# One level of Strassen products in the expert stage of a decoder layer, with the low-rank weights folded in the first stretch

## The diff under test

Three parts.

First, the expert stage uses one level of Strassen's scheme (the form with seven products and shared sums). Tokens go in two pairs of batches; an expert on a pair is a unit, and a unit has two input rounds (gate and up, half of the hidden width each) and one output round, 48 rounds in all. Each round does 7 block products, in the order 1, 5, 6, 2, 7, 3, 4, on two banks each, into four bank pairs A, D, E, C. Between the products, ScalarE copies a partial sum from one bank pair to another, or to SBUF, and TensorE then accumulates upon the copy. VectorE adds the saved parts, and from them makes the hidden values and their sums; GpSimd makes the sums of weight slices and the low halves of hidden values and of token sums ("differences").

```diff
+STEPS = [(m, x) for m in (1, 5, 6, 2, 7, 3, 4) for x in range(2)]
+COPIES = [(name, x) for name in ("D", "s5", "s2", "C") for x in range(2)]
+BANK = {"A": 0, "D": 2, "E": 4, "C": 6}
+PART = {1: "A", 5: "E", 6: "A", 2: "D", 7: "A", 3: "E", 4: "C"}
...
+            for r, (kind, n, f) in enumerate(C_ROUNDS):
+                for m, x in STEPS:
+                    if m in (1, 5):
+                        wait_free(pe, r, PART[m], x)
+                    elif m in (6, 2):
+                        pe.wait_ge(c_copied, copied(r, "D", x))
+                    elif m == 7:
+                        pe.wait_ge(c_copied, copied(r, "s2", x))
+                    elif m == 3:
+                        pe.wait_ge(c_copied, copied(r, "s5", x))
+                    else:
+                        pe.wait_ge(c_copied, copied(r, "C", x))
...
+                        if m == 5 and x == 0 and n < PAIRS and f == 0:
+                            pe.wait_ge(xs_lo, 2 * p + 2)
+                        mm = product(banks[:, bank, :], lambda h, i: w16[x][:, f, h, W_BLK[m], i],
+                                     lambda h, i: xc[:, p, h, X_BLK[m], i], 2, first, True)
...
+                        for t in range(2):
+                            ts = slice((2 * x + t) * P, (2 * x + t + 1) * P)
+                            mm = product(banks[:, bank, t * 256:(t + 1) * 256], lambda h, i: mid16[:, (2 * n + i) % 3, h, M_BLK[m], ts],
+                                         lambda h, i: wd16[:, h, D_BLK[m], i], 2, first and t == 0, t == 1)
...
+            def copy(r, name, x):
+                m, part = {"D": (1, "A"), "s5": (5, "E"), "s2": (6, "A"), "C": (7, "A")}[name]
+                act.wait_ge(c_mm, after(r, m, x))
...
+                scaled(dst, banks[:, c_bank(part, x), :], 1.0).then_inc(c_copied, 1)
...
+            def differences(p, k):
+                for j, blk in enumerate((0, 2, 3, 1)):
+                    nc.gpsimd.tensor_tensor(xsum[:, j], xc[:, p, 0, blk, k], xc[:, p, 1, blk, k], ALU.add).then_inc(xs_step, 1)
...
+                nc.gpsimd.tensor_tensor(xc[:, p, 1, 4:8, k], xsum[:, :, :], xc[:, p, 0, 4:8, k], ALU.subtract).then_inc(xs_lo, 1)
```

```diff
+            for u in A_START_PE:
+                if u[0] == "turn":
+                    turn_factor(u[1])
+                elif u[0] == "fold":
+                    low_rank(u[1])
+                else:
+                    at = next_part(A_PE, A_NEXT).index(u)
+                    heads(next_part(A_PE, A_NEXT), None, 0, [], at, at + 1)
+            at = next_part(A_PE, A_NEXT).index(("cat0", 0))
+            pe.wait_ge(lora_added, 24)
+            heads(next_part(A_PE, A_NEXT), None, 0, [], at)
...
+            def add_product(n):
+                dve.wait_ge(wf_loaded[n], 16)
+                for t in range(4):
+                    dve.wait_ge(lora_mm, 4 * n + t + 1)
+                    stt(out=w_raw[n][:, t], in0=banks[:, t, :], scalar=1.0 / (SW * SW), in1=w_raw[n][:, t],
+                        op0=ALU.mult, op1=ALU.add).then_inc(lora_added, 1)
...
+            dve.wait_ge(cat_stored, 16)
+            dve.wait_ge(fold_stored, 5 * 16)
             heads(own_part(A_DVE, ("res", "ln")), 0, 1)
```

```diff
-            with pe.Fori(0, B - 1) as b:
+            for b in range(B - 1):
                 cross(B_BODY_PE, b, b + 1, B_BODY_PE)
```

More of the change, by code:

```diff
@@ L133 @@
 """)
+B_THIRD_ACT = steps("""
+    aT.0 cT.0 cT.1 cT.2 cT.3 A.0 top.2 aT.1 A.1 xT.0 top.3 A.2 aT.2 aT.3 xT.1 A.3 ln.0 sc.0 sc.1 xT.2 xT.3 x2.0
+    x2.1 xs.0 first.0 CW.0 sc.2 CW.1 first.1 x2.2 CW.2 CW.3 x2.3 sc.3
+""")
+B_LAST_ACT = steps("""
+    aT.0 ws.0 aT.1 xs.1 w.0 top.2 top.3 ws.1 aT.2 aT.3 w.1 ws.2 w.2 ln.0 ws.3 x2.0 x2.1 x2.2 x2.3 w.3
+""")
 B_BODY_DVE = steps("""
@@ L169, in bank_before, with rounds @@
     return None, False
[L173 to L194, removed]
+PAIRS = B // 2
+UNITS = E * PAIRS
+def rounds():
+    yield "in", 0, 0
+    yield "in", 0, 1
+    for n in range(1, UNITS):
+        yield "in", n, 0
+        yield "out", n - 1, None
+        yield "in", n, 1
+    yield "out", UNITS - 1, None
+C_ROUNDS = list(rounds())
+C_AT = {u: r for r, u in enumerate(C_ROUNDS)}
+STEPS = [(m, x) for m in (1, 5, 6, 2, 7, 3, 4) for x in range(2)]
+STEP = {s: k for k, s in enumerate(STEPS)}
+COPIES = [(name, x) for name in ("D", "s5", "s2", "C") for x in range(2)]
+COPY = {c: k for k, c in enumerate(COPIES)}
+BANK = {"A": 0, "D": 2, "E": 4, "C": 6}
+PART = {1: "A", 5: "E", 6: "A", 2: "D", 7: "A", 3: "E", 4: "C"}
+W_BLK = {1: 0, 2: 1, 4: 2, 5: 3, 6: 4, 7: 5, 3: 6}
+X_BLK = {1: 0, 2: 1, 3: 3, 5: 4, 7: 5, 6: 6, 4: 7}
+M_BLK = {1: 0, 2: 1, 4: 2, 5: 3, 6: 4, 7: 5, 3: 6}
+D_BLK = {1: 0, 2: 1, 3: 2, 5: 3, 6: 4, 7: 5, 4: 6}
+SLICES = [(e, m, f) for e in range(E) for m, f in ((0, 0), (1, 0), (0, 1), (1, 1), (2, 0), (2, 1))]
+SLICE_AT = {u: q for q, u in enumerate(SLICES)}
+EARLY = 4
+MID_ORDER = ("m11", "m22", "S3", "S1", "S2", "m21", "S4")
+MID_BLK = {"m11": 0, "m21": 1, "m22": 2, "S1": 3, "S2": 4, "S3": 5, "S4": 6}
 GOLDEN_CENTER = 1.0 / math.e
@@ L324, in decoder @@
-        rs1 = sb(ctx, "rs1", [P, 8, NT])
[L325 to L334, removed]
+        w_top = sb(sa, "w_top", [P, 3, 4, 512])
@@ new lines, in decoder @@
+        raw_q, raw_o = x1row, tsc
+        region.close()
+        w16 = [sb(ctx, f"w16_{m}", [P, 2, 2, 7, 2, P], F16) for m in range(2)]
+        wd16 = sb(ctx, "wd16", [P, 2, 7, 2, 256], F16)
+        stage = sb(ctx, "stage", [P, 2, 1024])
+        wsum = sb(ctx, "wsum", [P, 4, 256])
+        sil = sb(ctx, "sil", [P, 512])
+        m11 = sb(ctx, "m11", [P, 512])
+        m21 = sb(ctx, "m21", [P, 512])
+        mid16 = sb(ctx, "mid16", [P, 3, 2, 7, 512], F16)
+        msum = sb(ctx, "msum", [P, 4, 512])
@@ L391, in decoder @@
         x2_kept = sem("x2_kept")
[L392 to L395, removed]
+        la_loaded = [sem(f"la{n}_loaded") for n in range(6)]
+        lb_loaded = [sem(f"lb{n}_loaded") for n in range(6)]
+        wf_loaded = [sem(f"wf{n}_loaded") for n in range(6)]
         la_turned = sem("la_turned")
@@ L407, in decoder @@
         r_step = sem("r_step")
-        c_ready = sem("c_ready")
-        c_drained = [sem(f"c_bank{k}_drained") for k in range(8)]
+        c_mm = sem("c_mm")
+        c_copied = sem("c_copied")
+        sil_ready = sem("sil_ready")
+        c_sum = sem("c_sum")
+        mid_step = sem("mid_step")
         mid_hi = sem("mid_hi")
@@ new lines, in wait_slice, with x_blocks, wait_spare @@
+        def wait_slice(eng, q):
+            if q < EARLY:
+                eng.wait_ge(w_early, 3 * (q + 1))
+            else:
+                eng.wait_ge(w_late, 3 * (q - EARLY + 1))
+        def x_blocks(b, half, cols):
+            first = 2 * (b % 2)
+            return xc[:, b // 2, half, first:first + 2, :, cols].rearrange("p b k n -> p (b k) n")
+        def wait_spare(eng, r, k):
+            if r == 0:
+                return
+            kind, n, f = C_ROUNDS[r - 1]
+            if kind == "in":
+                v = 2 * n + f
+                eng.wait_ge(mid_step, 8 * v + (2, 5, 3, 5)[k])
+                if k == 1:
+                    eng.wait_ge(mid_lo, 7 * v + 2)
+            else:
+                eng.wait_ge(out_step, 16 * n + (6, 8, 10, 12)[k])
@@ L525, in _ @@
             sp.wait_ge(st_ready, B * H + FREE)
+            sp.wait_ge(bw_lo, 1)
             load_x1(0)
             sp.wait_ge(x1_written, NT)
-            for m in range(3):
-                sp.dma_start(stage[:, m], a[WN[m]][0].rearrange("(t p) n -> p t n", p=P)).then_inc(stage_loaded[m], 16)
-            with sp.Fori(0, B - 1) as b:
+            for b in range(B - 1):
                 sp.wait_ge(b_ready["cT"], upto(b, ("cT", 3)))
@@ L546, in _ @@
[L546 to L557, removed]
@@ L565, in _ @@
+            sp.wait_ge(b_ready["sc"], upto(B - 1, ("sc", 3)))
+            sp.wait_ge(b_ready["xT"], upto(B - 1, ("xT", 3)))
+            for q in range(len(SLICES)):
+                if q >= 2:
+                    wait_slice(sp, q - 2)
+                load_slice(q)
             y = a["y"].rearrange("(c t p) d -> c p t d", p=P, t=TT)
@@ new lines, in _, with slice_blocks @@
+            cross([u for u in B_FIRST if u[0] in COPIED], 0)
+            cross(B_BODY_POOL, 1)
+            cross(B_BODY_POOL, 2)
+            cross(B_BODY_POOL[:8], 3)
+            differences(0, 0)
+            cross(B_BODY_POOL[8:], 3)
+            differences(0, 1)
+            def slice_blocks(q):
+                m = SLICES[q][1]
+                if m < 2:
+                    raw = stage[:, q % 2].rearrange("p (t h n) -> p t h n", t=4, h=2)
+                    a11, a12, a21, a22 = raw[:, 0:2, 0], raw[:, 2:4, 0], raw[:, 0:2, 1], raw[:, 2:4, 1]
+                    sums = [wsum[:, j].rearrange("p (k n) -> p k n", k=2) for j in range(4)]
+                else:
+                    raw = stage[:, q % 2].rearrange("p (h n) -> p h n", h=2)
+                    a11, a12, a21, a22 = raw[:, 0, 0:256], raw[:, 0, 256:512], raw[:, 1, 0:256], raw[:, 1, 256:512]
```

(200 more changed lines are left out.)

693 lines of the change are left out of this document (340 added, 353 removed).

## The program it belongs to

```python
weights = _router_weights(x, Wr, temperature)
gate = jnp.einsum('btd,edf->ebtf', x, Wg)
up = jnp.einsum('btd,edf->ebtf', x, Wu)
gate = gate.at[:NL].add(jnp.einsum('btd,edr,erf->ebtf', x, Ga, Gb))
up = up.at[:NL].add(jnp.einsum('btd,edr,erf->ebtf', x, Ua, Ub))
mid = jax.nn.silu(gate) * up
out = jnp.einsum('ebtf,efd->ebtd', mid, Wd)
out = out.at[:NL].add(jnp.einsum('ebtf,efr,erd->ebtd', mid[:NL], Da, Db))
return jnp.einsum('bte,ebtd->btd', weights, out)
```

## Where the time went without the edit

| what | value |
|---|---|
| median of three runs | 1772.39 us (1771.8 to 1775.59) |
| span of the profiled execution (its own time is not listed apart from the three) | 1769.8 us |
| TensorE busy | 1557.9 us, 88% |
| VectorE busy | 892.2 us, 50% |
| ScalarE busy | 615.0 us, 35% |
| GpSimd busy | 480.9 us, 27% |
| mean granted TensorE clock | 0.947 |
| chain that ended last | PE 65%, DVE 19%, issue 11% |

### Its profile

One profiled execution on the slowest core, in us unless ns is written; L12 is line 12 of the kernel. 1 busy time (PEld: TensorE's weight loads), 2 busy tenths in 40 slices (PEclk: granted clock), 3 DMA queues, 4 the chain that ended last, 5 costly groups with the idle time before them and its releaser, 6 DMA issues.

```text
span 1769.8 us, 24010 instructions
## 1 busy us (share of the span) xinstructions
PE 1557.9 (88%) x9152; PEld 790.6 (45%) x9152; DVE 892.2 (50%) x1551; ACT 615.0 (35%) x850; POOL 480.9 (27%) x406
## 2 busy tenths in 40 slices
PE   3686777766689888599999999999999999999997
PEld 1354555444444444344444444444444444444443
DVE  3589797998769999751321311311312221233135
ACT  3266664655644455441221211211211311221223
POOL 6375553743421222311121111111111111211210
PEclk9699988898799999699999999999999999999999
DMA  2100000002130201220010200200200200000001
GB/s 92 43 31 26 17 34 26 24 26 96 45 123 25 71 24 41 72 96 1 7 65 1 72 0 1 72 0 1 72 1 0 84 1 1 7 1 0 1 24 71
DMA packets 31014, 61.75 MB, mean 35 GB/s; under 512 B 5568, under 2 KB 6208, under 8 KB 29888
## 3 DMA queue, kind: packets, MB, share of 16 engines
q1 hardware_dynamic: 30336, 56.09, 9.3%
q10 hardware_dynamic: 576, 4.19, 0.6%
HBM read 43.37 MB, written 4.19 MB: 27 GB/s over the span
## 4 chain that ended last, share of the span: by engine, by line
PE 65%; DVE 19%; issue 11%; ACT 2%; POOL 2%; DVEq 1%; ACTq 0%; POOLq 0%
PE banks L685 61%; DVE nmf L1269 5%; DVE plo L1283 2%; DVE cat L1252 1%; PE banks L748 1%; PE banks L736 1%; DVE att L1293 1%; DVE wk L1374 1%; DVE top L1378 1%; DVE kcT L1259 1%; DVE qcT L1279 1%; DVE qcT L1259 1%; POOL stage L668 1%; DVE top L1367 1%; DVE vnext L1217 0%
## 5 line engine op out<-in xcount | busy, mean ns | idle before, releaser
L685 PE MATMUL banks<-x2T,w 128*128 128x512 f16 x3072 | 668.8, 380 | 1.8 <-ACT rt L962 1.6
L685 PEld LDWEIGHTS banks<-x2T,w 128*128 128x128 f16 x3072 | 300.7, 98 | 365.0 <-issue 4.6
L675 POOL TENSOR_TENSOR mid<-midf,mid 128x512 f16<-128x512 f32 x128 | 147.7, 1154 | 843.4 <-ACT mid L962 843.4
L1519 DVE SCALAR_TENSOR_TENSOR midf<-banks,sil 128x512 f32<-128x512 f32 x128 | 88.5, 691 | 500.6 <-PE banks L685 476.3
L685 PE MATMUL banks<-w,mid 128*128 128x512 f16 x1536 | 335.5, 379 | 0.0
L685 PEld LDWEIGHTS banks<-w,mid 128*128 128x128 f16 x1536 | 150.1, 98 | 181.7 <-issue 1.3
L1527 DVE SCALAR_TENSOR_TENSOR resid<-banks,wt,resid 128x512 f32<-128x512 f32 x128 | 95.8, 750 | 218.4 <-PE banks L685 218.4
L962 ACT ACTIVATE mid<-midf 128x512 f16<-128x512 f32 x128 | 80.6, 630 | 345.3 <-DVE midf L1519 345.3
L1185 ACT ACTIVATE sil<-banks 128x512 f32<-128x512 f32 x128 | 76.1, 595 | 306.3 <-PE banks L685 306.2
L633 POOL TENSOR_TENSOR plo<-pf,phi 128x896 f16<-128x896 f32 x64 | 130.3, 2037 | 162.5 <-ACT phi L962 162.1
L1269 DVE TENSOR_REDUCE nmf<-banks 128x1 f32<-128x512 f32 (+3 forms) x256 | 107.3, 480 | 15.6 <-PE banks L750 15.2
(11 more groups left out here) (216 smaller groups left out, 1838.2 us busy)
## 6 DMA issues: line engine op xcount, KB each, us to landing
stage<-in_Wg SPq DMA_DIRECT2D x8, 1024.0 KB, 5.4
stage<-in_Wu SPq DMA_DIRECT2D x8, 1024.0 KB, 7.0
stage<-in_Wd SPq DMA_DIRECT2D x8, 1024.0 KB, 8.2
vcat<-vnext SPq DMA_DIRECT2D x8, 528.0 KB, 3.2
x_in<-in_x SPq DMA_DIRECT2D x4, 1024.0 KB, 5.3
x_res<-in_x SPq DMA_DIRECT2D x4, 1024.0 KB, 5.6
c_raw<-in_ctx SPq DMA_DIRECT2D x4, 1024.0 KB, 7.1
x1row<-resid SPq DMA_DIRECT2D x4, 1024.0 KB, 4.8
```

The lines of the kernel that those rows point to most:

```text
L675: nc.gpsimd.tensor_tensor(mid16[:, c % 2, 1, f, :], midf[:, n % 2, :], mid16[:, c % 2, 0, f, :], ALU.subtract).then_inc(mid_lo, 1)
L685: mm = nc.tensor.matmul(out, l(x, i), r(y, i), start=(i == 0 and j == 0), stop=(i == n - 1 and j == 2))
L1519: stt(out=midf[:, n % 2, :], in0=c_bank(e, u), scalar=SM / (SX * SW), in1=sil[:, n % 2, :], op0=ALU.mult, op1=ALU.mult).then_inc(c_read(e, ...
```

## A guess before measuring

The prediction took TensorE to bound the expert stage, where most of the change acts. Its terms summed as 1772 - 117 - 8 - 5 + 15 + 12 + 8 + 10 = 1687 us, range 1655 to 1740.

## On the chip

New time over old: 0.9549, so faster.

The changed kernel takes 1695.73 us (median of four runs, 1692.4 to 1698.57) against 1773.14 us before: a ratio of 0.9549, 95% interval 0.9528 to 0.9571. The profiled execution took 1692.4 us, its span is 1690.6 us. By the page TensorE is busy for 1443.2 us (85%), VectorE 1273.0 us (75%), ScalarE 903.6 us (53%) and GpSimd 846.8 us (50%).

A forecast was written before the change was run, and what follows sets the result against it.

The forecast's parts named there:

- Products: Expert stage: 4608 products cost 992 us; seven eighths issued in 48 rounds cost 579 + 296 = 875 us, 117 less.
- The other engines keep up: Input round of 18.1 us: ScalarE busy 14 us, each copy wanted 3.9 us after its product, so no steady stall.
- strongest way to slower: Chain copy, add, silu, half, copy in in-order queues: rounds of 20.6 us lose 115 us, near 1800 us; slower 0.08.
- Waits in the stage: Expert stage: 12 us for the third round held up, and 10 us of small stalls at expert borders.
- GpSimd's token differences: Second pair's differences, near 14 us each on top of GpSimd's 8 to 11 us a round, delay the third round: 12 us.
- expert borders: Expert stage: small stalls where one expert follows another, 10 us more.
- First stretch: Six folds put about 25 us on VectorE; the head transposes wait for all of them: 15 us more.
- Cross attention: Last cross-attention batch: taking out the low-rank steps and wide low halves gives perhaps 5 us less.
- Tail: Final normalisation takes eight tiles at once instead of four: 8 us more.
- 117 and 8 less: Expert stage: 117 us saved by issuing seven eighths of the products, 8 us by dropping 36 low-rank products inside the seventh expert.
- 992 + 8: Expert stage before the change: 992 us for 4608 products, 8 us for 36 low-rank products inside the seventh expert.

## Afterwards

### Why the prediction was right, and where its terms were off

The forecast was 1687 us in a range of 1655 to 1740; the kernel takes 1695.7 us.

The main cause of the outcome is that TensorE set the length of the expert stage before and still does, and now issues seven eighths of its products: a unit of work (one expert on one pair of batches) takes 54.6 us with TensorE busy for every microsecond, and 62.4 us when the missing eighth is put back, which is 16 x 7.8 = 125 us over the 16 units. With the eighth put back the whole kernel took 1812.5 us, slower than the 1773 us of the kernel before, so the other parts of the change together cost time.

- Products: 875 us were forecast for all rounds, by 0.2153 us for a matmul of 512 columns and 0.11 for one of 256. Sixteen steady units make 873.6 us. This step was right, the cost of narrow matmuls included.
- The other engines keep up: right, for this kernel; between 846 and 1600 us TensorE waits for nothing. But the forecast argued in part from the sum of busy times (14 of 18 us on ScalarE), and that overstates the room. With a sixth of the products left out a unit shrank by 5.4 us and not by 9.05: the copy that TensorE wants 4.3 us into a round stands on ScalarE behind the chain add, silu, half of the round before, and let TensorE go on only 5.6 and 6.9 us into two of the three rounds. This chain is what the forecast named as its strongest way to slower, so it does come next, at 49.2 us a unit against 54.6; how much shorter a unit could still get was not tested.
- Waits in the stage: 22 us were forecast, 12 for GpSimd's token differences in the third round and 10 at expert borders. The stage has 33.9 us above its steady units, 23.1 us of them waits, and the rest mainly clock lost around them (a mean granted clock of 0.91 up to 846 us, 1.00 from there to 1600 us). Nothing stands at expert borders. What the forecast overlooked is one-off work in the in-order queues that feed TensorE: near the end 5.75 us for a copy behind the first final normalisation in ScalarE's queue (gone when that was moved one round later), and at the start the router, whose functions stand before a copy on ScalarE and whose 45 small steps stand before the adds on VectorE. The waits at the start sum to 15.5 us, the longest 6.9 us for that copy; it fell to 3.0 us with the router left out and to 3.6 us with the token differences left out. With the router left out a wait of 9.1 us for the differences showed in the third round, where the forecast had put it, and 14.0 us remained in all; with the differences left out 8.0 us remained. So the two delays cover each other in part, and they are linked: the first 19 of the router's VectorE steps took 15.1 us beside the differences and 7.1 us without them. The stage was 11.0 us shorter without the differences, near the 12 that the forecast gave for them, but it had put them down as a wait for GpSimd alone, and the router at nothing (7.1 us of the stage).
- First stretch: +15 us forecast, because the transposes of the heads wait for the six folds of the low-rank weights; +15.9 measured at the end of attention. The wait that was told is there, and delays the first attention scores by 10.4 us (67.0 to 77.4 us). The forecast did not have a second one: VectorE stands still for 14.6 us for stores that were issued late, and a part of that is made up afterwards. With the stores issued as each fold ends the wait vanished and the kernel took 1688.5 us (1680 to 1696). That the sum fits so well is partly luck: in five other profiled kernels with the same first stretch attention ended 19.8 to 30.7 us later than before.
- Cross attention: -5 forecast for its last part, -4.8 measured over the whole of it. Tail: +8 forecast, +8.7 measured.

Of the 8.7 us between forecast and result, 3.3 lie between the median and the profiled execution (1692.4 us). There the expert stage saved 98.9 us, 4 less than the 103 of its terms (117 and 8 less, 12 and 10 more); the other stretches are within 1 us. The term that was mis-sized is the waits inside the expert stage, 22 us forecast and 33.9 measured. More than half of that miss is hidden by another: the stage of before was put at 992 + 8 = 1000 us and lasted 1006.4, which is luck.

### What to carry to other kernels

Where one engine is busy for all of a long stage, price a saving by counting its instructions times their start-to-start distance in that stage, and look for what is given back at the stage's two ends, where one-off work (a router, a normalisation, first operands) stands in the same in-order queues as the copies that feed the busy engine. Whether the other engines keep up is a question of when the last link of the chain ends within the next round, not of their busy share: 57% busy on ScalarE was already close to the limit here. A store should be issued when its data are ready, not behind a wait for something else, where an engine will wait for it to land.

### What the runs showed of the hardware

GpSimd's subtractions of 128x512 became slower beside VectorE: 1.15 us in the kernel before, where VectorE read one operand from PSUM; after the change the low halves of the sums took 1.60 us in the median (1.15 at least), and VectorE's own sum of two SBUF operands beside them 1.64 us in the median against 0.68 at least. The Trainium skill, "GPSIMD Engine Reference", section "1. Specifications", says that GpSimd shares its SBUF interfaces with VectorE and that VectorE instructions with two SBUF inputs contend with it; the trace agrees.

ScalarE's copies from one PSUM bank to another took 0.579 us for 128x512, no more than its copies from PSUM to SBUF (0.602 us), and TensorE accumulated upon them without a wait in the steady rounds.

The clock granted to TensorE in the first 60 us differs between executions of nearly the same program: 0.97 to 1.00 in three of the profiled kernels with the change, 0.83 to 0.89 in the four others. The end of attention lies anywhere from 421.5 to 436.3 us in them, and not in the order of that clock (433.5 us in the one at 0.97), which makes differences of a few microseconds in the whole time unsafe, as with the stores and the normalisation; there the trace of the place decided.
